# Graph layer on one core: digit reads in five pieces, run tables read once, ranking in 91 steps

## The edit

Each group's digits are read in five pieces, each with a semaphore of its own; for groups 2 and 3 the pieces are issued at chunk positions 48, 56, 64, 72 and 80 of the group two before, between the stores, and not all at 64. The run tables are read into 32 partitions once, and copied from there, in place of four reads into four bands of partitions. The ranking takes 91 steps and begins 14 steps ahead, in place of 99 and 22: the Gram products begin four steps sooner within it, the table look-ups come every third step and not every fourth. The gather buffer `xg` is cleared by ACT, ten calls, and no longer by GpSimd.

```diff
     PAIRS = NCH // 2
-    TICKS = 99
-    LEAD = 22
+    TICKS = 91
+    LEAD = 14
     QT = 4
...
             with ExitStack() as tables:
-                boffX = sb("boffX", [P, NB], F32, tables)
-                acX = sb("acX", [P, NB], F32, tables)
-                apX = sb("apX", [P, NB], F32, tables)
+                boffX = sb("boffX", [32, NB], F32, tables)
+                acX = sb("acX", [32, NB], F32, tables)
+                apX = sb("apX", [32, NB], F32, tables)
                 boffT = sb("boffT", [P, NS], F16, tables)
...
         s_init = sem("s_init")
+        s_xclear = sem("s_xclear")
         s_vset = sem("s_vset")
...
         s_hl = [sem(f"s_hl{g}") for g in range(GROUPS)]
-        s_st = sem("s_st")
+        s_st = [sem(f"s_st{q}") for q in range(5)]
         s_stc = sem("s_stc")
...
         CONSTS = 13
-        INITS = 11
+        INITS = 10
 
...
 
-            def digits_in(g):
+            def digits_in(g, q):
                 sp.wait_ge(s_hl[g], 48)
...
                     sp.wait_ge(s_gram, NGRAM * g)
+                c = slice(q * TG * EP // 5, (q + 1) * TG * EP // 5)
                 for a, (lo, hi) in enumerate(((0, HI), (HI, HI + 8), (HI + 8, KS))):
-                    sp.dma_start(ST[lo:hi, 0:TG * EP], hl_dram[a, g:g + 1, :].to_broadcast([hi - lo, TG * EP])
-                                 ).then_inc(s_st, 16)
+                    sp.dma_start(ST[lo:hi, c], hl_dram[a, g:g + 1, c].to_broadcast([hi - lo, TG * EP // 5])
+                                 ).then_inc(s_st[q], 16)
 
...
             digits_out(0)
-            digits_in(0)
+            for q in range(5):
+                digits_in(0, q)
             for g in range(1, GROUPS):
...
             sp.dma_start(y_dram[ROWS:ROWS + 2, :], frow[0:2, :]).then_inc(s_zput, 16)
-            digits_in(1)
+            for q in range(5):
+                digits_in(1, q)
 
...
                 sp.wait_ge(s_rput, 112)
-                for w in range(4):
-                    q = slice(32 * w, 32 * w + RUNS + 1)
-                    sp.dma_start(boffX[q, :], run_dram[0, 0:RUNS + 1, 0:NB]).then_inc(s_rget, 16)
-                    sp.dma_start(acX[q, :], run_dram[1, 1:RUNS + 2, 0:NB]).then_inc(s_rget, 16)
-                    sp.dma_start(apX[q, :], run_dram[1, 0:RUNS + 1, 0:NB]).then_inc(s_rget, 16)
+                q = slice(0, RUNS + 1)
+                sp.dma_start(boffX[q, :], run_dram[0, 0:RUNS + 1, 0:NB]).then_inc(s_rget, 16)
+                sp.dma_start(acX[q, :], run_dram[1, 1:RUNS + 2, 0:NB]).then_inc(s_rget, 16)
+                sp.dma_start(apX[q, :], run_dram[1, 0:RUNS + 1, 0:NB]).then_inc(s_rget, 16)
 
...
                     load_x((i - 160) // 3)
-                if (2 * i + 2) % CH == 64 and 2 <= (2 * i + 2) // CH + 2 < GROUPS:
-                    digits_in((2 * i + 2) // CH + 2)
+                if (2 * i + 2) % CH in (48, 56, 64, 72, 80) and 2 <= (2 * i + 2) // CH + 2 < GROUPS:
+                    digits_in((2 * i + 2) // CH + 2, ((2 * i + 2) % CH - 48) // 8)
                 if i == 149:
...
             pool.memset(epsc[:, :], EPS).then_inc(s_const, 1)
-            for t, val in ((xg, 0.0), (gkey, -1.0)):
+            for t, val in ((gkey, -1.0),):
                 pool.memset(t[:], val).then_inc(s_init, 1)
...
                     pool.wait_ge(s_init, INITS)
+                    pool.wait_ge(s_xclear, R // 2)
                 if c >= R:
...
             def hot_rows(g, q):
-                v.wait_ge(s_st, 48 * (g + 1))
+                v.wait_ge(s_st[q], 48 * (g + 1))
                 c = slice(q * TG * EP // 5, (q + 1) * TG * EP // 5)
...
                     remainder(g, k - 26)
-                if 38 <= k < 38 + 4 * NLOOK and k % 4 == 2:
-                    pick(g, (k - 38) // 4)
-                if k == 64:
+                if 36 <= k < 36 + 3 * NLOOK and k % 3 == 0:
+                    pick(g, (k - 36) // 3)
+                if k == 56:
                     slots(g)
-                if 65 <= k < 65 + 3 * NEB:
-                    (hot_slots, hot_chunks, hot_values)[(k - 65) % 3](g, (k - 65) // 3)
-                if k == 98:
+                if 57 <= k < 57 + 3 * NEB:
+                    (hot_slots, hot_chunks, hot_values)[(k - 57) % 3](g, (k - 57) // 3)
+                if k == 90:
                     decode(g)
...
             def run_steps():
-                v.wait_ge(s_rget, 192)
+                v.wait_ge(s_rget, 48)
                 link(v.tensor_tensor(acX[:, :], acX[:, :], apX[:, :], ALU.subtract))
...
                     q = slice(32 * w, 32 * w + 32)
-                    link(v.tensor_copy(boffT[q, :], boffX[q, :].rearrange("p (s w) -> p s w", w=4)[:, :, w]))
-                    link(v.tensor_copy(daT[q, :], acX[q, :].rearrange("p (s w) -> p s w", w=4)[:, :, w]))
+                    link(v.tensor_copy(boffT[q, :], boffX[:, :].rearrange("p (s w) -> p s w", w=4)[:, :, w]))
+                    link(v.tensor_copy(daT[q, :], acX[:, :].rearrange("p (s w) -> p s w", w=4)[:, :, w]))
                 link(v.tensor_copy(hiI[:, 0, :], daT[:, :]))
...
                     offsets(g, (k - 20) // 2)
-                if 26 <= k < 26 + NGRAM:
-                    gram(g, k - 26)
-                if 29 <= k < 29 + NGRAM:
-                    rank(g, k - 29)
-                if 36 <= k < 36 + 4 * NLOOK and k % 4 == 0:
-                    look(g, (k - 36) // 4)
-                if 68 <= k < 68 + 3 * NEB:
-                    permute(g, (k - 68) // 3, (k - 68) % 3)
+                if 22 <= k < 22 + NGRAM:
+                    gram(g, k - 22)
+                if 25 <= k < 25 + NGRAM:
+                    rank(g, k - 25)
+                if 35 <= k < 35 + 3 * NLOOK and k % 3 == 2:
+                    look(g, (k - 35) // 3)
+                if 60 <= k < 60 + 3 * NEB:
+                    permute(g, (k - 60) // 3, (k - 60) % 3)
 
...
             act.preload_act_table_set("sqrt_and_others")
+            act.wait_ge(s_init, 3)
+            for n in range(R // 2):
+                act.activation(xg[:, 2 * n:2 * n + 2, :].rearrange("p k c -> p (k c)"), zeros16[:, :], ACT.Copy
+                               ).then_inc(s_xclear, 1)
             act.wait_ge(s_const, CONSTS)
...
                     coarse(g, k - 25)
-                if 27 <= k < 27 + NGRAM:
-                    equal(g, k - 27)
+                if 23 <= k < 23 + NGRAM:
+                    equal(g, k - 23)
 
```

## What the kernel has to compute

```python
h = relu(layernorm(x))                       # x: (50000, 256) float32
index = src * 7 + edge_type                  # one segment for each (node, type)
sums = segment_sum(h[dst], index, 350000)
cnt = segment_sum(ones, index, 350000)
mean = sums / maximum(cnt, 1)[:, None]
out = x + mean.reshape(50000, 7 * 256) @ W   # W: (1792, 256)
```

## The kernel as it stood

| | before |
|---|---|
| time, median of 3 runs | 1361.78 us (1360.81 to 1369.45) |
| profiled execution | 1359.81 us |
| its span | 1358.4 us |
| TensorE busy | 1134.7 us (84%) |
| VectorE (DVE) busy | 936.1 us (69%) |
| ScalarE (ACT) busy | 879.4 us (65%) |
| GpSimd (POOL) busy | 842.8 us (62%) |
| first gather, last gather of `x` | 114.1 us, 772.9 us |

### Profiler output for the unedited kernel

The page is one execution under the profiler, slowest core; times in us unless marked ns, Lnnn a source line. Parts: engine busy times, 40 slices in busy tenths (PEclk is TensorE's granted clock), DMA queues, the critical chain, the costliest instruction groups (busy, mean ns, idle before and its releaser), DMA issues. The chain is left out here.

```text
span 1358.4 us, 28331 instructions
## 1 busy us (share of the span) xinstructions
PE 1134.7 (84%) x9095; PEld 937.3 (69%) x9095; DVE 936.1 (69%) x2811; ACT 879.4 (65%) x1889; POOL 842.8 (62%) x828
## 2 busy tenths in 40 slices
PE   1564899878999689999489957998989999989996
PEld 0352678756788567887367846787768877778785
DVE  7678748669477694785166415777678787877784
ACT  1412878669777697878368965575656766666674
POOL 3005757757477574777467627777667777777770
PEclk9975899979999899999689987999989999999998
DMA  5231557866468664666478835899989999999972
GB/s 123 50 93 51 142 140 189 202 182 169 127 179 201 194 171 127 180 179 179 135 217 264 242 109 165 287 320 303 297 284 313 317 317 309 315 311 304 314 247 105
DMA packets 136245, 283.65 MB, mean 209 GB/s; under 512 B 28452, under 2 KB 84150, under 8 KB 135606
## 3 DMA queue, kind: packets, MB, share of 16 engines
q0 software_dynamic: 45056, 108.54, 29.8%
q1 hardware_dynamic: 76980, 122.09, 29.3%
q10 hardware_dynamic: 14066, 51.21, 9.6%
HBM read 198.78 MB, written 106.69 MB: 225 GB/s over the span
## 5 line engine op out<-in xcount | busy, mean ns | idle before, releaser
L468 POOL DMA_INDIRECT xg<-in_x_dram,gidx x416 | 448.5, 1078 | 314.0 <-DVE gidx L704 120.1
L489 POOL DMA_INDIRECT yw<-y_by_slot,wbeg_i x392 | 383.9, 979 | 165.3 <-issue 144.7
L1267 ACT ACTIVATE sel<-sel,wgt 128x128 f32<-128x128 f16 x784 | 336.7, 512 | 198.0 <-DVE wgt L884 188.1
L928 PE MATMUL pY<-W,hT 128*128 x1664 | 441.0, 389 | 13.9 <-ACT yb L1247 10.9
L928 PEld LDWEIGHTS pY<-W,hT 128*128 128x128 f32 x1664 | 290.8, 195 | 42.7 <-issue 19.3
L1233 ACT ACTIVATE h<-xg,nmr,rstd 128x256 f32<-128x256 f32 x416 | 246.6, 593 | 18.5 <-DVE nmr L746 18.5
L1247 ACT ACTIVATE yb<-pY 128x512 f32<-128x512 f32 x208 | 124.3, 597 | 133.7 <-PE pY L928 105.7
L1055 PE MATMUL pT<-identf,h 128*128 128x128 f32 x832 | 166.9, 283 | 50.5 <-ACT hT L1240 47.7
L928 PE MATMUL pY<-yw,sel 128*128 128x256 f32 (+1 forms) x784 | 198.6, 397 | 1.6
L928 PE MATMUL pT<-yw,sel 128*128 128x256 f32 x784 | 196.8, 394 | 1.3
L732 DVE BATCH_NORM_STATS2 st<-xg 128x6 f32<-128x256 f32 x416 | 162.8, 413 | 20.3 <-DMA xg<-in_x_dram,gidx 19.4
(11 more groups left out here) (210 smaller groups left out, 1442.9 us busy)
## 6 DMA issues: line engine op xcount, KB each, us to landing
y_by_slot<-yb SPq DMA_DIRECT2D x208, 258.0 KB, 3.2
xs<-in_x_dram SPq DMA_DIRECT2D x97, 512.0 KB, 7.4
out_dram<-ob ACTq DMA_DIRECT2D x97, 512.0 KB
ST<-digits SPq DMA_DIRECT2D x4, 2734.4 KB
xg<-in_x_dram,gidx POOLq DMA_INDIRECT x416, 3.7
yw<-y_by_slot,wbeg_i POOLq DMA_INDIRECT x392, 5.9
W<-in_L_gnn_weights_dram SPq DMA_DIRECT2D x2, 896.0 KB, 14.1
ST<-digits SPq DMA_DIRECT2D x4, 195.3 KB
```

The source lines that it names most:

```text
L468: pool.indirect_dma_start(xg[:, k, :], None, x, bass.IndirectOffsetOnAxis(ap=gidx[:, c:c + 1], axis=0), bounds_check=last_node, oob_is_err ...
L489: pool.indirect_dma_start(yw[0:CAP, j, w, :, :].rearrange("p r c -> p (r c)"), None, y_dram[:, :], bass.IndirectOffsetOnAxis(ap=wbeg_i[0:C ...
L928: return pe.matmul(o, a, b, skip_group_check=True, **k)
L1267: act.activation(sel[:, s % 2, a, :], sel01[:, s % 3, :, a], ACT.Copy, scale=wgt[:, s % 2, a:a + 1]).then_inc(s_sel, 1)
```

## Measured

Faster: a run takes 5.1% less time than it did.

The kernel takes 1292.7 us (median of 4 runs, 1291.55 to 1307.26), against 1365.35 us before in the same comparison (median of 4, 1360.81 to 1369.45). The ratio is 0.9493, with a 95% interval from 0.9415 to 0.9571. The profiled executions took 1293.22 and 1359.81 us, with spans of 1291.8 and 1358.4 us, 66.6 us apart.

The account below looks back on a forecast made before the run. TensorE was taken to set the pace from first gather to last product, interrupted by delayed stores of finished rows. Gains of 27 + 17 + 2.5 + 4 - 4 = 46.5 us gave 1315 us, range 1300 to 1332.

Parts of the forecast that it names:

- two standstills at the digit broadcasts: TensorE in the chunk loop, stores queued behind the single 2.7 MB broadcast: 2 x 11.3 us plus half clock, 27 us won.
- less 4 for pieces that still delay stores: SyncE's queue in the chunk loop: 4 us taken off the gain because digit pieces still delay stores.
- standstill at the run tables: Twelve reads occupy SyncE from 638.6 to 660.5, no store issued, TensorE waits 19.4 us; three reads win about 17 us.
- DVE's wait for the first digits: At the kernel's start DVE waited 3.02 us for all digits; 2.5 us of it counted as won.
- one-hot batches of the next ranking, ahead of the first statistics: At the start, some 5.4 us of batches leave the path; about 4 us count, the rest being the gathers' latency.
- the clearing on ACT and ranking in 91 steps move work without changing its sum: Gather buffer clearing and the ranking's schedule: work only moves, so no gain was entered in the sum.
- the fear that the last group's gathers would limit the gain: Last group, run-table term: a gather takes about 1.3 us, which limits what is won to about 17 us.
- the ring of six output pairs: Output rows in the chunk loop: a piece needs about a fifth of 21 us, well within the ring's depth.
- the half clock behind the first two standstills: TensorE after each digit-broadcast standstill: about 2 us each for the half clock that follows, within the 27 us.
- the loss of 68 us that was named as the way to a slower kernel: Denser ranking makes DVE the limit in 3 x 91 steps, pieces still delay stores: 1384 us; slower given 0.01.

## Review

### Why the prediction had the direction and missed the size

The main cause of the gain is the end of three standstills of TensorE in the loop over chunks (11.3, 11.2 and 19.4 us without a product), which with what follows them had cost 47.7 of the 66.6 us between the two traces. Two came from the digit broadcasts of groups 2 and 3: with the digits in five pieces at five places as the only change, the kernel took 1328.6 us, not 1361.29 us. One came from the twelve reads of the run tables: with these read once as the only change, it took 1337.59 us. The prediction was 46.5 us less than 1361.78 us, 1315 us, with 1300 to 1332 as its range; the kernel takes 1292.7 us. Of the 20.1 us by which the traces differ more than forecast, 7.4 come from a step that was put at nothing, 4.7 from the run tables, 3.0 from the broadcasts, 1.0 from two small terms, and 4.1 are not assigned. Term by term, in us (an index table is the part of `gidx` that ends a group's ranking; index table 0 opens the way to the first gather):

| term | forecast | between the traces | with this part alone |
|---|---|---|---|
| two standstills at the digit broadcasts | 27, less 4 for pieces that still delay stores | 26.0 | 25.6 |
| standstill at the run tables | 17 | 21.7 | 20.9 |
| DVE's wait for the first digits | 2.5 | 3.1 | 3.1 |
| one-hot batches of the next ranking, ahead of the first statistics | 4 | 4.35 | 4.3 |
| clearing the gather buffer on ACT | 0 | 4.3 | 5.2 |
| order of the ranking in group 0 | 0 | 3.1 | 2.8 |
| index table 2 to 3, and the last stage | 0 | 1.4 and 2.7 | not assigned |

- **The step "the clearing on ACT and ranking in 91 steps move work without changing its sum" failed.** Both shorten the path to the first index table, which all later work waits for. GpSimd's clearing of 4.36 us ran while DVE wanted to shift the source indices: that shift took 5.99 us, and 1.68 us in the kernel after, where GpSimd is done 4.3 us sooner. With the clearing moved as the only change, the table came 5.2 us sooner, too little to show in the kernel's time (ratio 0.9984, interval 0.994 to 1.0028). The long row stood in the trace before: 5.99 us, where the same shape takes 0.42 us. The Trainium skill, "SBUF — State Buffer", "Who interferes with whom", says that DVE in its two-port modes and GpSimd take turns on one pair of ports, and that the one that comes second is blocked, not slowed; the trace agrees, in that the shift ended 0.26 us behind GpSimd's last instruction in one kernel and 0.28 us in the other. It differs in who came second: the page gives the ports to whoever issues first, but the shift began at 5.65 us, ahead of the clearing at 6.55 us, and waited it out. That the shift ran in a two-port mode no trace here shows.
- **The order of the ranking**, the other half of that step, was taken as worth nothing in group 0, though that group's ranking runs alone and its order is its length. There the Gram products start sooner and the look-ups stand closer: from DVE's first look at the digits to the index table, 75.92 us became 72.85 us. With the ranking's schedule as the only change, the table came 2.8 us sooner.
- **The run tables were mis-sized, 17 for 21.7 us**, by the fear that the last group's gathers would limit the gain. Its 104 gathers took 161.9 us from the index table to the last gather, and now 141.6 us, 1.36 us each; they gave back 20.3 us.
- **The digits: the size nearly held, the mechanism did not.** The prediction had the stores stand behind the broadcast in SyncE's queue. With the broadcasts issued by ACT into its own queue, TensorE stood still for 11.95 and 12.02 us, the time did not change (ratio 1.0017), and a store took up to 22.8 us to land. It is the 3 MB asked for at once (reads of 2734, 195 and 98 KB) that delay whatever else is under way, the gathers too, which were never in that queue: before, DVE waited 8.5 us for them in the first standstill. Cut in five but queued in a row, the waits were still 8.57 and 8.25 us; with four stores between the pieces there were none, so the 4 us set aside for what the pieces might still delay were not spent. That a piece apart is short enough for the ring of six output pairs held; that the queue was the reason did not, so that the term came out near is in part luck. The Trainium skill, "Trainium Kernel Development and Optimization", "Key Constraints", says that transfers issued by different engines run on the same 16 DMA engines, so that another issuer saves only issue time; this run agrees.
- **The run reads: their number alone was not the cause, their rows were.** The prediction put the standstill down to twelve reads in SyncE's queue, the last of 2.35 us each. That they hold it is right, but a read need not take so long: with twelve reads of 32 rows in place of 29 each was issued in some 0.4 us, and the kernel took 1338.31 us against 1362.99 us. Spreading twelve reads of 29 rows over four places gave back only 6.2 of 21 us. The Trainium skill, "DMA: Bandwidth & Descriptors", "Why a DMA increments its semaphore by 16 and not by 1", says that a transfer is dealt to as many DMA engines, at most 16, as divide the count of its outermost dimension: by it 29 rows go to one engine, and 32 to sixteen. The traces agree: the packets of the reads of 29 rows ran one behind another for 28.5 us, those of the reads of 32 rows up to 14 at a time for 6.1 us; which engines they ran on the records do not tell.
- **What held:** Some 2 us each had been put down for the half clock behind the first two standstills. TensorE's granted clock was 0.50 from 275 to 285 us, around the end of the first, and 1.00 in the kernel after from 130 to 640 us; the two stretches fell by 26.0 us for 22.5 us of standing still. TensorE's pace between the standstills was nearly the same (index table 2 to 3, with at most the last 1.9 us of the second standstill in it: 159.50 and 158.13 us). The denser ranking cost at most 1.2 us in a stretch of the loop where it was the only change, so that the loss of 68 us that was named as the way to a slower kernel did not come about. The one-hot term held in size; 2.2 us of its 4.35 show at the first statistics (5.77 us behind the index table, then 3.56), the rest between them and the first product.

What the last stage gave, 2.7 us, and the 1.4 us between index tables 2 and 3 are left open: without any change to the last stage, the runs with single parts had it between 554.5 and 557.2 us, against 555.1 before and 552.4 after.

### What to carry to other kernels

A large transfer in the middle of a pipelined loop is cut and spaced so that the ring of buffers covers each piece; a free queue alone does not help while the DMA engines are full (busy for 0.89 or more of the time from 250 to 275 us before). Before reads are made fewer or moved, the count of their rows is looked at: three rows more in each of twelve reads were worth as much here as nine reads less. And an operation that takes fourteen times as long as its like is a term of its own, above all on the path ahead of a stage that everything waits for.

### What was not expected of the hardware

- A read of 29 rows of 1568 bytes took SyncE 1.3 to 3.6 us to issue behind the first three or four, one of 32 rows 0.34 to 0.72 us. The packets of the first ran one at a time, those of the second up to 14 at a time. With twelve of the first in a row TensorE stood still for 19.4 us.
- A DVE shift of 100 x 500 integers, whose like takes 0.42 us by itself, took 5.99 us beside GpSimd's clearing: it waited out several GpSimd instructions, those that began after it too.
- A broadcast of 2.7 MB delayed stores and gathers as much from a second queue (standstills of 12 us) as from the stores' own (11.3 us).
